# An adjacency load released by the comparison three tiles back instead of by the landing three tiles back

**Trace summary.** The page is one execution under the profiler, slowest core; times in us unless marked ns, Lnnn a source line. Parts: engine busy times, 40 slices in busy tenths (PEclk is TensorE's granted clock), DMA queues, the critical chain, the costliest instruction groups (busy, mean ns, idle before and its releaser), DMA issues.

```text
span 830.9 us, 14177 instructions; the slowest of 8 cores (828.1 to 830.9 us)
## 1 busy us (share of the span) xinstructions
PE 659.5 (79%) x5440; PEld 550.3 (66%) x5440; DVE 569.6 (69%) x1368; ACT 209.6 (25%) x455; POOL 25.8 (3%) x31
## 2 busy tenths in 40 slices
PE   5997667566579788897888869778887879878896
PEld 3886445445459677786767758666675758666686
DVE  6766538587677768677686776757657578667667
ACT  5682117668430201001020010201101020112222
POOL 0000000000000000000000000000000001000000
PEclk9999999999999999999999999999998999999999
DMA  9999999999999999999999999999999999999993
GB/s 279 337 342 341 334 340 340 339 341 338 337 323 339 336 347 333 334 331 338 340 332 337 334 340 338 334 336 332 340 341 338 335 338 325 336 334 340 342 330 113
DMA packets 38495, 273.86 MB, mean 330 GB/s; under 512 B 4273, under 2 KB 4658, under 8 KB 5554
## 3 DMA queue, kind: packets, MB, share of 16 engines
q1 hardware_dynamic: 38450, 273.30, 97.6%
HBM read 272.76 MB, written 0.52 MB: 329 GB/s over the span
## 4 chain that ended last, share of the span: by engine, by line
DMA 85%; DVE 5%; PE 3%; ACT 3%; issue 2%; SPq 1%; DVEq 0%; ACTq 0%
DMA adj_in<-in_adj 82%; DMA adj_in<-in_first_adj 4%; DVE eq L742 2%; ACT gt L468 2%; PE agg_ps L1022 1%; DVE head L771 1%; ACT y L509 1%; DVE stats L777 0%; SPq L397 0%; PE strip_ps L984 0%; PE agg_ps L1025 0%; SPq L374 0%; PE agg_ps L1027 0%; PE side_ps L992 0%; PE strip_ps L992 0%
## 5 line engine op out<-in xcount | busy, mean ns | idle before, releaser
L1022 PE MATMUL agg_ps<-h,eq 128*128 128x258 f16 x4032 | 509.5, 282 | 149.5 <-PEq L352 123.8
L1022 PEld LDWEIGHTS agg_ps<-h,eq 128*128 128x128 f16 x4032 | 394.9, 100 | 251.0 <-issue 158.1
L742 DVE TENSOR_SCALAR eq<-adj_in 128x2048 f16<-128x2048 int32 (+1 forms) x260 | 314.7, 1212 | 218.6 <-DMA adj_in<-in_adj 214.2
L1065 PE MATMUL strip_ps<-y,prob 128*128 (+1 forms) x1024 | 127.1, 277 | 1.9 <-PEq L352 1.6
L1065 PEld LDWEIGHTS strip_ps<-y,prob 128*128 128x128 f32 x1024 | 120.0, 192 | 5.0 <-issue 2.0
L479 ACT ACTIVATE agg_raw<-agg_ps 128x258 f32<-128x258 f32 x63 | 23.8, 386 | 365.4 <-PE agg_ps L1022 363.9
L872 DVE SCALAR_TENSOR_TENSOR prob<-r_row,g_col,mask 128x1024 f32<-128x1024 f32 (+3 forms) x68 | 82.8, 1221 | 2.7 <-issue 0.5
L468 ACT ACTIVATE gt<-adj_in,cst 128x2048 uint8<-128x2048 int32 x32 | 63.2, 1997 | 47.2 <-DMA adj_in<-in_adj 47.2
L424 POOL TENSOR_TENSOR head<-head,a_and_b 128x512 f32<-128x512 f32 x16 | 20.1, 1262 | 681.8 <-DVE head L771 622.9
L771 DVE SCALAR_TENSOR_TENSOR head<-agg_raw,scale_deg,head 128x128 f32<-128x128 f32 x126 | 36.8, 347 | 1.5
L497 ACT ACTIVATE log_var<-mean_var,cst 128x4 f32<-128x4 f32 (+2 forms) x21 | 6.2, 297 | 121.9 <-DVE mean_var L780 121.9
(11 more groups left out here) (119 smaller groups left out, 227.1 us busy)
## 6 DMA issues: line engine op xcount, KB each, us to landing
adj_in<-in_adj SPq DMA_DIRECT2D x246, 1024.0 KB, 9.5
adj_in<-in_first_adj SPq DMA_DIRECT2D x8, 1024.0 KB, 20.8
head<-in_x SPq DMA_DIRECT2D x3, 1024.0 KB, 17.5
adj_in<-in_adj SPq DMA_DIRECT2D x3, 512.0 KB, 7.6
head<-in_x SPq DMA_DIRECT2D x1, 640.0 KB, 4.3
head<-in_x SPq DMA_DIRECT2D x1, 512.0 KB, 6.3
adj_in<-in_adj SPq DMA_DIRECT2D x2, 256.0 KB, 7.6
out_rows<-adj_in SPq DMA_DIRECT2D x2, 192.0 KB, 1.9
```

The source lines that it names most:

```text
L742: nc.vector.tensor_scalar(eq[:, g % EQ_RING, part], adj_in[:, g % ADJ_RING, part], 1.0, None, ALU.is_equal).then_inc(eq_made if g < CHUNKS ...
L1022: mm = nc.tensor.matmul(agg_ps[:, bank, 0:HW], rows, h[:, j, 0:HW], start=first, stop=last)
L1065: mm = nc.tensor.matmul(strip_out(i), prob[:, n % PROB_RING, i * P:(i + 1) * P], y[:, rows, :], start=(n == 0 and i % PER_BANK == 0), stop ...
```

**Old kernel.**

| | us |
|---|---|
| measured, median of 3 runs | 828.29 (826.83 to 829.42) |
| the profiled execution | 832.74 |
| its span, slowest core (all cores 828.1 to 830.9) | 830.9 |
| PE busy | 659.5 (79%) |
| DVE busy | 569.6 (69%) |
| ACT busy | 209.6 (25%) |
| DMA of the chain that ended last | 85% of the span |
| moved by DMA | 273.86 MB, mean 330 GB/s |

**Task.**

```python
def _L0_gnn_ref(x, adj, W, b):
    a = (adj == 1).astype(x.dtype)
    deg = jnp.sum(a, axis=1, keepdims=True)
    agg = jnp.einsum('ij,jf->if', a, x) / deg
    return agg @ W.T + b

def _L1_gnn_ref(h, adj, W, a):
    wh = h @ W
    e = wh @ a[:F_OUT, :] + (wh @ a[F_OUT:, :]).T
    e = jnp.where(e > 0, e, ALPHA * e)
    e = jnp.where(adj > 0, e, NEG_BIG)
    attention = jax.nn.softmax(e, axis=-1)
    return jax.nn.elu(attention @ wh)

h = jnp.maximum(_layernorm(x, axis=-1), 0.0)
x = x + _L0_gnn_ref(h, adj, L0_gnn_W, L0_gnn_b)
h = jnp.maximum(_layernorm(x, axis=-1), 0.0)
x = x + _L1_gnn_ref(h, adj, L1_gnn_W, L1_gnn_a)
```

**Patch.** Load g, from step 72 on, waits for `eq_made` to say that tile g - 3 was compared. The wait for the landing of tile g - 3 is dropped there. Steps 56 to 71 keep their waits. Since the last loads now ask for later comparisons, three more tiles near the end get a `tick` memset (LAST_SLOT_WAIT goes from 249 to 252).

```diff
-    LAST_SLOT_WAIT = STEPS - 1 - ADJ_RING
+    COMPARED = 3
+    LAST_SLOT_WAIT = STEPS - 1 - COMPARED
...
                 if g >= ADJ_RING:
-                    sp.wait_ge(eq_made, g - ADJ_RING + 1)
                     limit = min([n for n in LIMIT_FROM if g >= LIMIT_FROM[n]], default=ADJ_RING)
-                    if limit < ADJ_RING:
+                    sp.wait_ge(eq_made, g - (ADJ_RING if limit > COMPARED else COMPARED) + 1)
+                    if COMPARED < limit < ADJ_RING:
                         adj_wait(sp, g - limit)
```

**Effect.** The kernel now needs 2.2% more time.

The changed kernel takes 847.18 us (842.96 to 849.21, 6 runs) against 827.97 us for the kernel before (826.83 to 829.42, 6 runs), a ratio of 1.0219 with a 95% interval of 1.0200 to 1.0239. That is 19.2 us, outside the predicted range and slower than even the rival's 839 us.

What follows compares the result with a forecast made beforehand. The prediction took the stream of adjacency tiles to bound the kernel. Its terms summed to nought on the path, except perhaps 0.5 us in a few residuals, so the likeliest time was 829.0 us, between 824 and 838.

Steps and rivals of the forecast that it cites:

- the rival: Each of 11 or so blocks after step 72 loses 1 us of transfers, for 839 us; slower by over 0.3% had 0.32.
- What bounds the kernel: Where the change acts, the adjacency tile stream bounds: DMA busy 1.00 at 338 GB/s, one 1.049 MB tile per 3.1 us.
- the rate to stay: The adjacency stream where the change acts was expected to stay at 338 GB/s.
- How late the release is: Loads wait for tile g - 3's comparison: as a rule 1.23 us after landing, after a residual 3.3 us, leaving 2.9 us ahead.
- about 8 us after its issue: Loads in the changed stream were expected to land about 8 us after issue instead of 9.5.
- 2.9 is over 2.4: After a residual 2.9 us of transfers stay ahead, a load needs at most 2.4: the queue runs dry hardly anywhere.
- the sum was nought: No net cost on the path, except perhaps 0.5 us in a few of the residuals.
- The 2.4 us themselves: Most that a load needs before its data flows: the 640 KB load's 4.3 us, of which 1.9 us is transfer.

**Why the prediction was wrong.**

**What bounds the kernel: right.** It is the stream of 1 MB adjacency tiles, one per 3.1 us and core. The changed kernel has the same work on every engine (DVE 569.7 us against 569.6) and a slower stream: 323 GB/s over the whole span where it was 330. The prediction had expected the rate to stay.

**The main cause of the 19.2 us.** When the tile three back is compared late, the load that waits for it is issued with too little ahead of it in the queue, and the DMA engines run dry. The lateness comes from the residual, a piece of other work of 4 us that VectorE does between two comparisons, once per block. In the eight full blocks behind the first loads the comparison after it ends 3.3 us later than its tile landed, and the load that it releases lands 4.3 us after the load before it instead of 3.2. The kernel in which only the 16 loads after a residual are released by the comparison, all others by the landing as before, took 846.32 us against 832.81, which is 1.6 of the 2.2%. Eleven of these 16 are 3 us late or more. A second such place, the first attention weights, for which VectorE waits 2.4 us on ScalarE, cost 0.38% by itself (835.86 against 832.57 us, with loads 72 to 79 alone released by the comparison). The other 157 loads, 1.3 us later each, cost 0.40% together (836.11 against 832.57 us).

**How late the release is: right.** The prediction read from the timeline that the comparison behind a residual ends 3.3 us after the landing, and took it that 2.9 us then pass until the load ahead lands. Measured: 3.34 us later, and 2.5 us to that landing. That an ordinary load is issued about 1.2 us later (1.3 measured) and lands about 8 us after its issue (8.1) was right too; such a load still lands one tile's time behind the one before it.

**The step that failed: "2.9 is over 2.4", the time until the load ahead has landed set against the time that a load needs before its data flows.** The 2.9 us were taken as transfers still to be done, and by that the sum was nought. A landing is the end of the last of a load's 16 parts, one for each DMA engine, and most engines run out of work before it. After a residual the first part of the load ahead landed 1.0 us after the issue, the mean one 1.6 us and the last 2.5 us after it, and only 1.2 us of transfers were not begun, by the trace's records of single DMA packets. On one core, where the load ahead landed 2.56 us after the issue, the rate fell to 66 GB/s between 1.9 and 2.4 us after it. In the kernel before, 6.2 us to the landing were 4.0 us of transfers. So engines stood idle before the new load's data came: after a late release the idle time comes to 0.6 us of all sixteen engines, where the kernel before has less than 0.1.

Counted from landing to landing, as the prediction counted, the need is not 2.4 us but 3.7. After a residual a load landed 6.8 us after issue, 3.1 us for its bytes and 3.7 us besides. With the landing two tiles back as the only release, where every load has 3.4 us ahead, the mean was 6.9 us, 3.8 us besides, and the kernel took 901.26 us. Against 2.5 us ahead this falls short by 1.2 us, of which 0.4 us came back since the tiles just ahead landed closer together.

The 2.4 us themselves were the 4.3 us of one 640 KB load at the start of the kernel, less 1.9 us for its bytes at 338 GB/s. As a bound on the start of the data it is not refuted: the first packet of that load began 1.0 to 1.3 us after the issue on every core, and in the stream the number of busy engines rose again from 1.4 us after the issue on. As a measure of what a load needs besides its bytes it was a poor one: in the same run the same load took from 4.1 to 5.6 us, core by core. Why the 16 engines come apart within a load was not tried and stays open.

The Trainium skill, "DMA: Bandwidth & Descriptors", section "Anatomy of one DMA", gives a fixed cost of about 2.0 us per transfer for DMAs issued from GpSimd, most of it the receipt of the last write. These are issued from SyncE, and the 3.7 to 3.8 us measured here also hold the time in which the engines finish the loads ahead at different moments, so they are no measurement of that cost. The last packet of the 640 KB load ended 0.3 to 0.4 us before its landing. The same page, section "Latency and other measured facts", says that memory access rises from 0.2 us to 2 us at high load; no run here separates that part.

**The other side was named, and right about these places.** The prediction's rival, one microsecond lost in each of 11 blocks for 839 us, had the mechanism and the number: eleven loads came 3 us late or more, and with the 16 loads after a residual alone released by the comparison the mean core lost 11.0 us between the landings of tiles 80 and 252. The count agrees in part by luck: the eleven places are eight full blocks and three shorter ones, not eleven blocks of 16 steps. The rival did not have the place near step 72 and the ordinary loads, and it took all cores to be alike. The mean core rose from 829.7 to 840.7 us in the profiled runs, 11.0 us; the slowest rose from 830.9 to 847.0 us. The metric is the slowest core, so the spread between cores makes up the rest. With only the 16 late releases, too, the cores lay between 833.6 and 846.8 us. Why a core falls behind its neighbours was not tried and stays open.

**VectorE as the one that releases is not the main cost.** With the comparison four tiles back instead of three the kernel took 834.52 us, 0.2% over the kernel before (832.81). With one more tile in flight the load released by the late comparison of a full block has 5.8 us ahead instead of 2.5, and lands 3.1 us after the load before it. What the last 0.2% are is open; the cores lay 3.4 to 8.7 us apart in its ten runs, and 1.0 to 5.5 us in the 13 of the kernel before.

**What to carry to other kernels.**

A load released by a consumer has the lateness of that consumer's worst moment: look for the longest piece of other work between two consumptions, not at the usual delay. Do not take the time until the load ahead lands for work that the engines still have: here 2.5 us to the landing were 1.2 us of transfers. If you count in landings, take the need besides the load's own bytes from loads in the running stream that have little ahead of them; that gave 3.7 us, where a load at the start of the kernel had given 2.4. If the release must come from the consumer, allow one more tile in flight: here that alone gave back 2.0 of 2.2%.

**What the runs showed of the hardware.**

Two loads of 1 MB in flight did not hold the rate of this stream, and three did. With three a core ran at 338 GB/s; with two it ran at 298, while its DMA share still read 0.90, so this share fell less than the rate did (10% against 12%). And time is not shared evenly once loads run short: in the profiled runs the cores lay within 3 us of each other with three in flight by landings, and between 883.5 and 904.1 us with two; over all runs the spread was at most 6.2 us with three and 14.5 to 20.6 us with two, though each core had the same bytes to move and no data passes between them.
